# Set 1's pair-swapped half computed by a projection block, four key rows a unit issued by POOL, and exponentials one step closer to the maxima

**Profiler page.** How to read it: one execution, slowest core, us unless ns; L and a number is a source line. 1 busy time by engine, 2 the same in 40 slices (tenths; PEclk the granted TensorE clock), 3 DMA queues, 4 the chain that set the end, 5 groups by cost and what they waited for, 6 DMA issues and landing times.

```text
span 173.2 us, 2748 instructions; the slowest of 8 cores (169.9 to 173.2 us)
## 1 busy us (share of the span) xinstructions
PE 150.6 (87%) x853; PEld 101.0 (58%) x853; DVE 121.0 (70%) x447; ACT 108.5 (63%) x199; POOL 81.8 (47%) x122
## 2 busy tenths in 40 slices
PE   3975699978999999979999889799999998999910
PEld 3833487664573465546556446455488776787900
DVE  1458726979545979888886988549849639468880
ACT  2834627694564896976677666766555397874800
POOL 8883017749439772443609692526743380202020
PEclk9999858985557999999999999999999999999975
DMA  3799940335143432431302000000000000000102
GB/s 91 183 236 179 272 167 0 129 76 183 25 178 79 144 95 61 163 72 19 68 11 49 2 0 0 0 6 0 0 0 4 0 0 0 0 2 0 64 4 64
DMA packets 5971, 11.37 MB, mean 66 GB/s; under 512 B 1729, under 2 KB 3522, under 8 KB 5922
## 3 DMA queue, kind: packets, MB, share of 16 engines
q1 hardware_dynamic: 4576, 9.27, 19.2%
q0 software_dynamic: 800, 1.49, 4.0%
q10 hardware_dynamic: 578, 0.40, 0.9%
HBM read 4.60 MB, written 0.52 MB: 30 GB/s over the span
## 4 chain that ended last, share of the span: by engine, by line
PE 44%; DVE 12%; POOL 11%; ACT 11%; issue 10%; DMA 8%; SPq 1%; POOLq 1%; DVEq 0%; ACTq 0%
PE banks L696 8%; PE banks L782 7%; PE banks L742 6%; PE banks L783 6%; PE banks L721 6%; DMA ropes<-rope 4%; ACT probs L967 3%; POOL probs L524 3%; DMA qT_all<-lo_all 2%; DVE banks L1247 2%; POOL qT_all L465 2%; DMA x_sb<-x 2%; DVE work L1305 2%; PE banks L587 2%; ACT alone_all L1033 2%
## 5 line engine op out<-in xcount | busy, mean ns | idle before, releaser
L1247 DVE CUSTOM_DVE_ANT_0 banks<-banks,later 128x128 f32<-128x128 f32 (+3 forms) x128 | 59.6, 517 | 20.7 <-PE banks L696 20.5
L967 ACT ACTIVATE probs<-banks 128x512 f32<-128x512 f32 (+1 forms) x88 | 44.5, 558 | 11.5 <-PE banks L721 10.7
L696 PE MATMUL banks<-alone_all,qT_all 96*128 96x512 f32 (+1 forms) x88 | 40.5, 467 | 4.5 <-DMA qT_all<-lo_all 1.3
L721 PE MATMUL banks<-qT_all,alone_all 104*128 104x128 f32 (+3 forms) x128 | 37.4, 352 | 2.1 <-ACT probs L967 1.2
L524 POOL TENSOR_SCALAR_AFFINE_SELECT probs<-probs 128x512 f32<-128x512 f32 x32 | 20.3, 638 | 34.3 <-ACT probs L967 34.2
L696 PEld LDWEIGHTS banks<-alone_all,qT_all 96*128 96x128 f32 x88 | 18.4, 210 | 23.1 <-DVE rowmax L1247 9.9
L721 PEld LDWEIGHTS banks<-qT_all,alone_all 104*128 104x128 f32 x128 | 24.6, 209 | 6.7 <-ACT probs L967 4.2
L742 PE MATMUL banks<-probs,v_sb 128*32 128x128 f32 (+3 forms) x256 | 24.4, 479 | 0.8 <-POOL probs L524 0.5
L439 POOL TENSOR_TENSOR rstd<-veps,neg_half 128x4 f32<-128x4 f32 x8 | 8.5, 1066 | 25.6 <-DVE veps L1199 25.6
L1247 DVE DVE_READ_ACCUMULATOR2_ANT rowmax<- 128x1 f32 x128 | 17.8, 139 | 0.0
L1033 ACT ACTIVATE alone_all<-banks,scales 128x512 fp32r<-128x512 f32 x15 | 10.4, 690 | 11.1 <-PE banks L783 11.0
(11 more groups left out here) (141 smaller groups left out, 247.7 us busy)
## 6 DMA issues: line engine op xcount, KB each, us to landing
ffn_f<-ffn_w SPq DMA_DIRECT2D x4, 704.0 KB, 14.6
w_hi<-ffn_f SPq DMA_DIRECT2D x4, 704.0 KB, 3.5
work<-work SPq DMA_DIRECT2D x6, 128.0 KB, 2.2
qT_all<-hi_all POOLq DMA_DIRECT2D x12, 64.0 KB, 1.9
alone_all<-hi_all SPq DMA_DIRECT2D x45, 16.0 KB
ropes<-rope SPq DMA_DIRECT2D x2, 256.0 KB, 6.2
out<-x_sb SPq DMA_DIRECT2D x4, 128.0 KB, 2.1
alone_all<-lo_all SPq DMA_DIRECT2D x24, 16.0 KB
```

The source lines that it names most:

```text
L696: nc.tensor.matmul(banks[:, BANK_S + n % SRING, 0:len(heads) * nk], qT[0:QK_ROWS, u % QRING, qt * P:nk], kT[0:QK_ROWS, u % KRING, heads[0] ...
L721: last = nc.tensor.matmul(banks[:, BANK_E + n % ERING, i * nq:(i + 1) * nq], kT[0:SCORE_ROWS, u % KRING, head, kt * P:(kt + 1) * P], qT[0: ...
L967: nc.scalar.activation(probs[:, kt, heads[0]:heads[-1] + 1, 0:nq], banks[:, BANK_E + n % ERING, 0:len(heads) * nq].rearrange("p (h n) -> p ...
L1247: last = nc.vector.tensor_tensor_reduce(score, score, later[:, (TILES - 1 - qt) * P:], 1.0, MASKED, ALU.add, ALU.max, rowmax[:, b, qt, hea ...
```

**Old kernel.**

| | us |
|---|---|
| Median of 3 runs | 174.77 (174.48 to 175.32) |
| The profiled execution's own time | 174.96 |
| Its span in the trace (slowest core) | 173.2 |
| PE busy | 150.6 (87%) |
| DVE busy | 121.0 (70%) |
| ScalarE (ACT) busy | 108.5 (63%) |
| POOL busy | 81.8 (47%) |
| PE busy from 42 to 54 us, granted clock 0.50 | 12.00 of 12.00 |
| PE busy from 66 to 76 us, granted clock 1.00 | 8.83 of 10.00 |

**Reference program.**

```python
qkv = x @ qkv_w.T + qkv_b            # x: (16, 512, 128), after a layer norm
q = _apply_rope(q, cos, sin)         # t * cos + _rotate_half(t) * sin
k = _apply_rope(k, cos, sin)
scores = jnp.einsum('bhid,bhjd->bhij', q, k) * scale
scores = jnp.where(causal, -jnp.inf, scores)
attn = jax.nn.softmax(scores, axis=-1)
out = jnp.einsum('bhij,bhjd->bhid', attn, v)
...
x = x + _layernorm(_L0_attn_ref(_layernorm(x, axis=-1), ...), axis=-1)
x = x + _layernorm(_L0_ffn_ref(_layernorm(x, axis=-1), ...), axis=-1)
```

**Patch.** Set 1's exchanged rows come from a matmul with a fifth block of the projection weights, so the two strided DMAs of set 1 go, and the swaps of sets 2 and 3 are issued behind unit 2's key rows. For each of units 2 to 7 POOL issues 4 of the 12 key rows just ahead of the 3 query rows (before: 3 key rows, of unit 2 alone). Exponentials and all that follows them are one step closer to the maxima (14, not 15). The max-row multipliers (`max_ones`, the blocks of minus ones under the keys) are issued by POOL behind unit 2's rows, no longer at the start. ScalarE clears both value tiles, POOL builds its selection matrices earlier, several warming matmuls go, and the first steps' side work is in another order.

```diff
-EXP_LAG = 15
-M_LAG = 13
-PV_LAGS = (23, 3), (23, 2), (25, 1), (29, 0)
-ROWS_LAG, TURN_LAG, NORM_LAG = 30, 31, 31
+EXP_LAG = 14
+M_LAG = 12
+PV_LAGS = (22, 3), (22, 2), (24, 1), (28, 0)
+ROWS_LAG, TURN_LAG, NORM_LAG = 29, 30, 30
...
-POOL_KEY_ROWS = 3
-PROJECTED = 4
+POOL_KEY_ROWS = 4
+PROJECTED = 5
...
-ON0_STEP, PROJ0_STEP, Y0_STEPS, XT0_STEP = 66, 71, (74, 75, 76), 95
-GATE_STEPS = (97, 99, 101, 102)
+ON0_STEP, PROJ0_STEP, Y0_STEPS, XT0_STEP = 65, 70, (73, 74, 75), 94
+GATE_STEPS = (96, 98, 100, 101)
...
-CLEAR_STEP = 14
+CLEAR_STEP = 13
...
-    for step, name in ((6, "xn1"), (8, "set2"), (10, "set3"), (11, "v1")):
+    for step, name in ((7, "xn1"), (8, "set2"), (10, "set3"), (11, "v1")):
...
-WARM_PICKED = 4
-
-WARM_STEPS = {4: 1, 6: 1, 7: 2, 9: 1, 10: 1, 12: 1, 14: 2}
-PICK1_STEP, VALUES0_STEP, UNIT1_STEP = 2, 3, 5
+
+WARM_STEPS = {6: 1, 9: 1, 11: 1, 14: 1}
+PICK1_STEP, VALUES0_STEP, UNIT1_STEP = 2, 4, 3
 
 
 XN0_BANKS = BANK_F, BANK_O
 FIRST_BANKS = (BANK_E, BANK_E + 1), (BANK_E + 2, BANK_S + 2)
-PICK_BANKS = (BANK_F, BANK_E, BANK_O), (BANK_E + 2, BANK_E, BANK_O)
+PICK_BANKS = (BANK_F, BANK_E, BANK_O), (BANK_F, BANK_E, BANK_O)
...
-            sp.wait_ge(set_left, 1)
-            swap_pairs(1)
-            for n in (2, 3):
-                sp.wait_ge(f_empty[f_bank(f"set{n}")], f_uses(f"set{n}"))
-                swap_pairs(n)
+                    sp.dma_start(swapped[odd::2], main[1 - odd::2]).then_inc(swapped_in[n - 2], 16)
+
             for u in range(2, UNITS):
                 wait_for_set(sp, u // PAIR)
                 wait_for_slot(sp, u)
-                key_rows(sp, u, range(POOL_KEY_ROWS if u == 2 else 0, KEY_ROWS), k_in[u % KRING])
+                key_rows(sp, u, range(POOL_KEY_ROWS, KEY_ROWS), k_in[u % KRING])
+                if u == 2:
+                    for n in (2, 3):
+                        sp.wait_ge(f_empty[f_bank(f"set{n}")], f_uses(f"set{n}"))
+                        swap_pairs(n)
...
-                    pool.wait_ge(swapped_in[n - 1], 16 * 2)
+                    if n == 1:
+                        pool.wait_ge(set_left, 2)
+                    else:
+                        pool.wait_ge(swapped_in[n - 2], 16 * 2)
...
-            def query_rows(u):
+            def unit_rows_in(u):
 
                 n, at, _ = unit_rows(u)
                 wait_for_set(pool, n)
-                if u >= QRING:
-
-                    pool.wait_ge(e_full, STEPS * (u - QRING + 1))
+                wait_for_slot(pool, u)
+                key_rows(nc.gpsimd, u, range(POOL_KEY_ROWS), k_in_pool[u % KRING])
...
-            nc.gpsimd.memset(v_sb[:, 0], 0.0).then_inc(consts_made, 1)
-            inverse_root("in0")
-            for r in range(KRING):
-                nc.gpsimd.dma_start(kT[QK_ROWS:SCORE_ROWS, r], max_ones).then_inc(max_ones_in, 16)
-
-            pool.wait_ge(xn0_half, 2)
             nc.gpsimd.memset(all_ones[:], 1.0)
             nc.gpsimd.memset(ones_r[:].bitcast(F32), 1.0)
             nc.gpsimd.memset(pick[:].bitcast(F32), 0.0).then_inc(pick_made, 1)
             pool.wait_ge(pick_made, 1)
-            for g in range(PAIR):
-                for n, (first, groups) in enumerate(((0, (0, 1)), (0, (2,)), (P // 2, (0, 2)), (P // 2, (1,)))):
-                    first += ROWS * g
-                    for group in groups:
-                        last = nc.gpsimd.tensor_copy(pick[:, g, n, ROWS * group:ROWS * (group + 1)],
-                                                     ident_r[:, first:first + ROWS].bitcast(F32))
-                last.then_inc(pick_made, 1)
+
+            def make_pick(g):
+
+                q_rows, k_rows = (ident_r[:, at + ROWS * g:at + ROWS * (g + 1)].bitcast(F32) for at in (0, P // 2))
+                parts = [pick[:, g, n].rearrange("p (c r) -> p c r", r=ROWS) for n in range(4)]
+                nc.gpsimd.tensor_copy(parts[0][:, 0:2], q_rows.unsqueeze(1).to_broadcast([P, 2, ROWS]))
+                nc.gpsimd.tensor_copy(parts[1][:, 2], q_rows)
+                nc.gpsimd.tensor_copy(parts[2][:, 0::2], k_rows.unsqueeze(1).to_broadcast([P, 2, ROWS]))
+                nc.gpsimd.tensor_copy(parts[3][:, 1], k_rows).then_inc(pick_made, 1)
+
+            make_pick(0)
+            inverse_root("in0")
+            inverse_root("in1")
+            make_pick(1)
             pool.wait_ge(v_w_in, 16 * 2)
             nc.gpsimd.tensor_copy(vb_parts[:, 0, :], vb[:]).then_inc(vb_split, 1)
-            inverse_root("in1")
-            pool.wait_ge(consts_made, 2)
+            pool.wait_ge(v_cleared, 1)
             nc.gpsimd.memset(ones_col[:, 0], 1.0).then_inc(consts_made, 1)
-            pool.wait_ge(v_cleared, 1)
-            nc.gpsimd.memset(ones_col[:, 1], 1.0).then_inc(consts_made, 1)
             pool.wait_ge(vb_split, 1)
             nc.gpsimd.tensor_tensor(vb_parts[:, 1, :], vb[:], vb_parts[:, 0, :].bitcast(F32), ALU.subtract).then_inc(vb_split, 1)
             for wanted in ropes_in:
                 pool.wait_ge(wanted, 16)
-            for part in range(4):
+            for part in range(3):
                 rotate(1, part)
-            wait_for_slot(pool, 2)
-            key_rows(nc.gpsimd, 2, range(POOL_KEY_ROWS), k_in_pool)
-            query_rows(2)
+            pool.wait_ge(v_cleared, 3)
+            nc.gpsimd.memset(ones_col[:, 1], 1.0).then_inc(consts_made, 1)
+            rotate(1, 3)
+            unit_rows_in(2)
+            for r in range(KRING):
+                nc.gpsimd.dma_start(kT[QK_ROWS:SCORE_ROWS, r], max_ones).then_inc(max_ones_in, 16)
...
-                    pe.wait_ge(k_in[u % KRING], 16 * (KEY_ROWS * slot_uses(u) - (POOL_KEY_ROWS if u % KRING == 2 else 0)))
-                    if u == 2:
-                        pe.wait_ge(k_in_pool, 16 * POOL_KEY_ROWS)
+                    pe.wait_ge(k_in[u % KRING], 16 * (KEY_ROWS - POOL_KEY_ROWS) * slot_uses(u))
+                    pe.wait_ge(k_in_pool[u % KRING], 16 * POOL_KEY_ROWS * slot_uses(u))
...
-            keep_warm(WARM_PICKED)
+
+            pe.wait_ge(rope_dve, 4)
+            nc.tensor.matmul(banks[:, BANK_E + 2], wqkv[:, 4 * P:5 * P], xnT[:], start=True, stop=True).then_inc(set1_full, 1)
...
-            nc.scalar.activation(v_sb[:, 1].rearrange("p t g c -> p (t g c)"),
-                                 later[:, 0:1].to_broadcast([P, TILES * GROUPS * V_COLS]), ACT.Copy).then_inc(v_cleared, 1)
+
+            def clear_values(b, tiles):
+                dst = v_sb[:, b, tiles[0]:tiles[-1] + 1].rearrange("p t g c -> p (t g c)")
+                nc.scalar.activation(dst, later[:, 0:1].to_broadcast([P, len(tiles) * GROUPS * V_COLS]),
+                                     ACT.Copy).then_inc(v_cleared, 1)
 
             def clear_keys(r, heads):
                 return nc.scalar.activation(kT[0:QK_ROWS, r, heads[0]:heads[-1] + 1, :],
...
-            clear_keys(2, range(PER // 2))
+            clear_values(0, range(TILES))
+            clear_values(1, range(half))
             for n, tokens in enumerate(token_halves):
                 act.wait_ge(xn0_turned, n + 1)
                 nc.scalar.activation(xnT[:, tokens], banks[:, XN0_BANKS[n], 0:TOKENS // 2], ACT.Copy).then_inc(xnT0_ready, 1)
+            clear_values(1, range(half, TILES))
+            clear_keys(2, range(PER // 2))
+            high_first(0)
             clear_keys(2, range(PER // 2, PER)).then_inc(slots_cleared, 1)
-            high_first(0)
             first_rows(0)
             high_first(1)
             act.wait_ge(set1_full, 1)
             nc.scalar.activation(raw[:, 0, 0, :], banks[:, BANK_E + 1], ACT.Identity, bias=qkb[:, 2:3]).then_inc(set_left, 1)
+            act.wait_ge(set1_full, 2)
+            nc.scalar.activation(raw[:, 0, 1, :], banks[:, BANK_E + 2], ACT.Identity, bias=qkb[:, 3:4]).then_inc(set_left, 1)
...
+            low_first(1)
             for s in range(END):
                 if s % STEPS == 0 and 0 < s <= MAX_END:
...
-                    low_first(1)
...
-    columns_of = first, first ^ 1, second
+    columns_of = first, first ^ 1, second, second ^ 1
```

More of the change, by code:

```diff
@@ L176, in build @@
         wproj = sb("wproj", [P, D])
-        qkb = sb("qkb", [P, 3])
+        qkb = sb("qkb", [P, 4])
         vb = sb("vb", [1, D])
@@ L253, in build @@
         ffn_in = sem("ffn_in")
-        swapped_in = [sem(f"swapped_in{n}") for n in range(1, SETS)]
+        swapped_in = [sem(f"swapped_in{n}") for n in range(2, SETS)]
         k_in = [sem(f"k_in{r}") for r in range(KRING)]
         q_in = [sem(f"q_in{r}") for r in range(QRING)]
-        k_in_pool = sem("k_in_pool")
+        k_in_pool = [sem(f"k_in_pool{r}") for r in range(KRING)]
         minus_made = sem("minus_made")
@@ L396, in swap_pairs @@
                 for odd in range(2):
-                    sp.dma_start(swapped[odd::2], main[1 - odd::2]).then_inc(swapped_in[n - 1], 16)
-            sp.wait_ge(set_left, 1)
-            swap_pairs(1)
-            for n in (2, 3):
-                sp.wait_ge(f_empty[f_bank(f"set{n}")], f_uses(f"set{n}"))
-                swap_pairs(n)
```

(14 more changed lines are left out.)

**Effect.** The kernel now needs 15.3% more time.

The changed kernel took 202.60 us (median of 4 runs, 201.19 to 204.33), the kernel before beside it 174.95 us (174.48 to 175.32): 27.7 us more, a ratio of 1.153 with a 95% interval of 1.147 to 1.159. The profiled execution took 202.08 us, its span is 200.3 us. The ratios in this document leave disturbed runs out, so they can differ a little from the quotient of two medians; of the changed kernel the runs of 202.08 and 201.44 us are then left (middle 201.8), and of the kernel with the key rows back on SyncE the one of 187.6 us.

What follows compares the result with a forecast made beforehand. Bound by the start-up chain up to step 22, then by the loop from exponential to diagonal mask to row issue to maxima. +4.0 + 3.9 - 0.9 - 2.3 = +4.7 us: 179.5 us, range 174.8 to 183.2.

Steps and rivals of the forecast that it cites:

- The start would gain 0.9 us: Start-up before unit 2: set 0's earlier low part, fewer warming matmuls and earlier picks give some 0.9 us.
- Minus ones in by 40.0, step 22 at 45.5, +4.0 us: Start of unit 2: minus ones issued behind its rows land at about 40.0, delaying its first maxima by 4.0 us.
- Four key rows cost +1.3 us a unit in three units, and 2.3 us of all would be hidden: Loop from unit 3: POOL's four key rows delay the query rows, +3.9 us over three units; 2.3 us may be hidden.
- the deduction of 2.3 us for a better clock: Whole sum: other limits and a better granted clock than the 0.50 from 42 to 54 us may hide 2.3 us.
- The end of the exponentials one step sooner, -0.9 us: End of the loop: the exponentials end one step sooner, which takes 0.9 us off.
- The way to faster, minus ones in before they are wanted since ScalarE comes to set 1 5 us sooner: Start: minus ones in before the scores want them, unit 2's first maxima 3 us earlier, near 172 us; faster 0.15.

**Why the prediction had the direction right and the size wrong.**

The prediction said 179.5 us, slower by 4.7; it was 202.6, slower by 27.7. Two parts of the change make up most of it, and each was named, but sized too small: +1.6 us (3.9 less 2.3 that might be hidden) for the rows issued by POOL against 14.2 measured, and +4.0 us for the minus ones against 7.2. Below, a unit is one eighth of a core's heads and has 11 steps, so step 22 is the first maxima of unit 2 and step 25 its fourth. The main cause is the issue of four key rows on POOL ahead of the query rows in every unit, with the lower clock that followed the longer waits: with those rows of units 3 to 7 back on SyncE the changed kernel took 187.6 us, 14.2 less than the 201.8 of the changed kernel. The second is the late issue of the blocks of minus ones: with that alone put back it took 195.4 us (194.0 and 196.8), some 7 less, and the kernel before with that alone moved took 7.2 more (181.7 against 174.5). With both undone it took 180.3 us (ratio to the kernel before 1.029, 1.018 to 1.040): 22.4 of the 27.7 us are these two.

**The start would gain 0.9 us: wrong, it lost 1.9.** The prediction counted VectorE's earlier low part and the earlier picks, and took POOL's turn of set 1, freed of its 9.06 us wait, to be free of cost. In the kernel before that turn began at 25.54. Now it runs from 17.35 on, beside the small operations of VectorE on which the start hangs. The timeline of the kernel before:

```profile
17.45 0.15 DVE L1419 SCALAR_TENSOR_TENSOR minus<-meanvar,rstd 128x4 f32<-128x4 f32 x1
```

and of the changed kernel:

```profile
17.00 2.84 DVE L1428 SCALAR_TENSOR_TENSOR minus<-meanvar,rstd 128x4 f32<-128x4 f32 x1
...
18.57 1.25 POOL L449 TENSOR_TENSOR work<-work,ropes 128x512 f32<-128x512 f32 x1
...
20.49 0.86 DVE L1244 TENSOR_SCALAR alone_all<-banks,head_mask 96x256 fp32r<-96x256 f32 x2
...
21.61 0.66 PE L697 MATMUL banks<-alone_all,qT_all 96*128 96x384 f32 x1 [4.39 <-DVE alone_all L1244]
```

The same operation on 128 x 4 numbers took 0.15 us and then 2.84 us: it ended at 19.84, just after POOL's second product (18.57 + 1.25 = 19.82). The first keys came behind it at 20.49 (before 18.27), and TensorE was idle for 4.39 us ahead of step 3. The Trainium skill, "SBUF — State Buffer", section "SBUF: two separate sides", states a rule for this: a VectorE operation with two inputs in SBUF and a GpSimd operation that reads SBUF take the shared ports as a whole, and the second to start blocks. The trace agrees, with 2.84 us for 0.15. With POOL held back until the keys were made, in the kernel with the two large parts undone, the operation took 0.41 us and step 3 came at 18.70 and not 22.03, so the wait is shown. The ratio to the kernel before went from 1.029 (1.018 to 1.040) to 1.0147 (1.0074 to 1.0221); as these intervals overlap, what the wait is worth at the end is not.

**Minus ones in by 40.0, step 22 at 45.5, +4.0 us: the mechanism right, the term too small.** They were in at 47.6, and step 22 ran at 53.87, +12.4 us. Undone alone, the move gave 10.1 us at step 25 and 7.2 us in the end. Two terms were off. POOL's low part was ready at 34.94 and not at 31.6, from the lost start. And the landing was taken at 2.22 us, that of the query rows in the steady loop, while four landings in a busy stretch took 2.1 to 6.7 us, and the last one counts. The kernel before had a nearer measure: there the same four blocks, issued from 6.46 on beside the loads of the start, landed 8.8 to 12.5 us after their issue, as its answer on that tensor says:

```profile
DMA to landing us min/median/max: 8.8/10.3/12.5
```

The stretches of the changed kernel (us, PE, PEld, DVE, ACT and POOL busy, granted clock, share and rate of DMA):

```profile
39.00:42.00 3.00, 0.00 (x0) 0.00 (x0) 0.00 (x0) 0.00 (x0) 2.42 (x5) 0.70 0.61 134
42.00:45.00 3.00, 0.00 (x0) 0.00 (x0) 0.00 (x0) 0.00 (x0) 0.00 (x0) 0.50 1.17 118
45.00:48.00 3.00, 0.37 (x2) 0.37 (x2) 0.00 (x0) 0.00 (x0) 0.00 (x0) 0.50 1.02 205
```

TensorE, VectorE and ScalarE stand still, and the DMA engines are full (1.17 and 1.02), with key rows, the swaps and a weight copy that SyncE issued from 37.9 to 43.9. The Trainium skill, "DMA: Bandwidth & Descriptors", section "Issuing engines are not separate DMA queues", says that transfers issued from different engines run on the same 16 DMA engines and interleave; the trace is in line with it, with a last landing of 6.69 us beside a quickest of 2.1. That SyncE's transfers are what held the blocks was not tried by itself. The clock also fell to 0.50 in the idle time.

**Four key rows cost +1.3 us a unit in three units, and 2.3 us of all would be hidden: wrong.** The price of one was right: four took 2.1 to 2.3 us (forecast: 0.55 each, 2.2). The cost of a unit in which the clock stayed near 1.00 was near the forecast too: unit 4 took 10.86 us from its first maxima to those of unit 5, before 9.80, +1.1, and unit 6 took 12.00, before 10.23, +1.8. But units 3, 5 and 7 ran partly at half clock. The stretches of the changed kernel on core 0, unit 4, then unit 5, and the first 12 us of unit 7:

```profile
81.00:92.00 11.00, 8.80 (x64) 5.02 (x64) 9.25 (x38) 7.53 (x16) 6.05 (x11) 0.97 0.18 36
92.00:106.00 14.00, 13.05 (x75) 7.38 (x75) 8.87 (x37) 6.93 (x14) 6.05 (x11) 0.78 0.15 29
...
118.00:130.00 12.00, 12.00 (x61) 6.49 (x60) 7.51 (x36) 5.57 (x11) 6.28 (x7) 0.57 0.00 1
```

Unit 3 took 15.28 us (before 10.34, +4.9), unit 5 13.68 us (before 9.25, +4.4), unit 7 to its last maxima 13.04 us (before 9.95, +3.1). The five units add up to the 15.3 us by which the delay grew, from 10.0 to 25.3. In the stretch from 118 to 130 TensorE is busy all 12.00 us at a granted clock of 0.57: work at about half speed followed the wait ahead of it. On this core such a stretch stood behind each of the three longer waits at the head of a unit (2.75, 2.13 and 2.37 us), and behind neither of the shorter (1.23 and 0.38 us). The last of the three ended with VectorE and not with rows: its statistics of `y`, the first batch's projected output, stood ahead of the maxima that TensorE waited for, and came behind a POOL operation on `y` that now stood behind four issues more. From the chain that ended last:

```profile
111.44 2.03 POOL alone_all L366 x4
...
115.00 1.29 POOL y L537
116.29 0.02 issue
116.31 0.49 DVE stats L1198 x2
```

A wait of some 2 us does not always bring the lower clock. On core 3 of the same execution the wait ahead of unit 5 was 2.05 us, the clock stayed at 1.00, and the unit took 10.8 us; cores 4 and 7 were like it (10.9 and 10.8). Its first maxima, and its stretch in the columns of the other stretches:

```profile
90.41 0.50 PE L697 MATMUL banks<-alone_all,qT_all 96*128 96x512 f32 x1 [2.05 <-DMA qT_all<-lo_all]
...
90.00:101.00 11.00, 9.91 (x73) 6.06 (x73) 8.59 (x37) 6.28 (x13) 6.26 (x12) 1.00 0.16 37
```

So the cores of one execution split most of the loss. With the clock at or near 1.00, units 4, 5 and 6 cost 1.1, 1.6 and 1.8 us more than before, and unit 7 nothing on core 1, where its clock was low for the shortest time (9.99 us); that is 4.5 us, near the 3.9 of the forecast. The half clock added 2.9 us to unit 5 and 3.1 us to unit 7 on core 0. The 4.9 us of unit 3 are not split, as the clock was low in it on all eight cores. In the kernel before the clock was 1.00 from 66 to 150 us. With the key rows on SyncE it was 1.00 from 80 to 117 us again, and the loop from step 25 to the last maxima took 58.4 us, against 72.7 changed and 59.1 before. So the cost in the loop was 14.3 us and not 3.9. The step that failed is the deduction of 2.3 us for a better clock: it had the wrong sign, since the clock became a cost of its own, some 6 us in units 5 and 7 alone.

**The end of the exponentials one step sooner, -0.9 us: does not show.** From the start of the last maxima to the end of the span it took 67.5 to 69.6 us over the eight cores of the changed kernel, and 66.8 to 67.8 before: more, not less. In the loop the lag is no cause of the loss either: with the key rows on SyncE it ran 0.7 us faster than before at a lag of 14, which is within the spread of the cores.

**The way to faster, minus ones in before they are wanted since ScalarE comes to set 1 5 us sooner: did not happen.** ScalarE took set 1's high part at 32.94, 2.4 us later than before, as its own queue (the exit of the normed rows' transposes, the keys of unit 1, the values, set 2) still stood ahead of it.

Open: with the rows issued by POOL, the late minus ones and POOL's early turn all undone, 1.5% is left (177.39 us), most of it between steps 3 and 14, which took 16.63 us on the profiled core and 14.37 before, at a granted clock of 0.57 from 20 to 34 us. The fewer warming matmuls are one candidate: with them back, but POOL not held, the ratio was 1.022 (1.014 to 1.030), which neither shows nor excludes it.

**What to carry to other kernels.**

When an engine issues transfers in order, price each new issue by what stands behind it in that engine's queue, and take the landing of the last of several from a stretch in which the DMA engines are as full as they will be (6.7 us here, where 2.2 was typical of the quiet loop). Where TensorE waits once per round of a loop, a microsecond more of waiting can cost several, since work after it may run at half the granted clock: look at the clock of the rounds beside each wait, on more than one core, before any of the loss is called hidden. And a wait off the critical path may be what kept an engine's work clear of another's: before taking it away, see what runs at the time to which the work moves.

**What the runs showed of the hardware.**

- A VectorE operation with two small inputs in SBUF, 0.15 us when POOL did nothing, took 2.84 to 2.86 us on six of the eight cores of the changed kernel. It had begun beside a small POOL subtraction, stood still through the remainder of it and through the two whole products that followed back to back, and ended 0.02 us after the second. On cores 1 and 3 it began beside the first product, ended 0.02 us after that one, and took 1.24 and 0.83 us, so there it did get in ahead of the second. With the products held back it took 0.40 to 0.41 us on all eight cores and ended 0.02 us after the small subtraction. VectorE's score maxima, which read scores from PSUM and only the mask from SBUF, kept their 0.57 us beside the same POOL products in the kernel before (26.48, with POOL at 25.54 to 28.07).
- TensorE's granted clock fell to 0.50 (1.2 GHz) in the stretch in which it did nothing for 11 us, and in stretches of 7 to 12 us with a mean of 0.54 to 0.64 (92 to 99 us, 118 to 126, 69 to 81) it was low again behind waits of 2.1 to 2.8 us. Behind waits of 2.05 to 2.14 us it stayed at 1.00 through unit 5 on three of the eight cores.
- Four transfers issued one behind the other on POOL's queue within 2.1 us, while SyncE issued others, landed 2.0 to 2.1 us (the first) to 6.5 to 7.1 us (the last) after their issue, over the eight cores.
